# A graph-network kernel with its aggregates, lifts and message layers in two row tiles of 64 rows instead of one of 128

### Which function is being tuned?

```python
def L0(x, adj):                       # k = 0
    m = adj @ x
    return tanh(concat([x, m]) @ W1 + b1) @ W2 + b2
def L1(x, adj):                       # k = 1
    return adj @ (x @ weight) + bias
def L2(x, adj):                       # k = 2, 3, 4
    h = x @ W_embed                   # 64 -> 128 features
    for i in range(3):
        h = relu(adj @ (h @ Wl[i] + bl[i]))
    return h @ W_proj + b_proj        # 128 -> 64 features
def L3(x, adj):                       # k = 5, 6, 7: the same with W0, W1, W2, Wout
    ...
for f in (L0, L1, L2, L3):
    x = layernorm(x + f(x, adj))
```

### What does the change do?

Each matmul of the aggregates, lifts and message layers that contracted 128 rows is split in two of 64 rows, one in the upper and one in the lower half of the array. Two row tiles may not write to the same PSUM bank at a time, so in phase 0 the upper rows of the operands go to the first half of the nodes (one bank) and the lower rows to the second half (the other bank); in phase 1 the two swap banks. At the swap TensorE waits until the last matmuls of phase 0 are finished (`agg_halved`, `lift_halved`, `msg_halved`). Both halves of an aggregate, a lift or a message layer are thus finished only at its end, and they are taken out of PSUM by two engines, the first half by ScalarE and the second by VectorE. A message layer (and a lift) is placed in two parts, with one step of the running aggregate between them; most message layers start at the swap of that aggregate. The aggregate of step 0 moves to another PSUM tile (`messages`, a half of the other graph's `den`). The layers back to 64 features, the aggregates of step 0 and of (1, 1), and the very last aggregate keep their form.

```diff
@@ -50,10 +50,10 @@
 WHOLE_FIRST, BIAS_FIRST = WHOLE_COL["gcn"], BCOL["gcn"]
-DENSE_AT = {(k, s): (6, 22) for k in range(8) for s in range(2)}
-DENSE_AT |= {(0, 0): (4, 6), (0, 1): (5, 12), (7, 1): (6, 6), (1, 0): (4, 4), (1, 1): (6, 6), (4, 0): (8, 8), (4, 1): (8, 8)}
-DENSE_AT |= {(k, s): (8, 15) for k in (2, 5) for s in range(2)}
-DENSE_AT |= {(7, 0): (6, 6), (0, 0): (9, 18)}
+DENSE_AT = {(k, s): (24, 24) for k in range(8) for s in range(2)}
+DENSE_AT |= {(0, 0): (4, 6), (0, 1): (5, 12), (7, 1): (6, 6), (1, 0): (5, 5), (1, 1): (6, 6), (4, 0): (8, 8), (4, 1): (8, 8)}
+DENSE_AT |= {(k, s): (11, 16 + 8 * s) for k in (2, 5) for s in range(2)}
+DENSE_AT |= {(7, 0): (6, 6), (0, 0): (9, 24)}
 LN_OF = {0: 0, 1: 1, 4: 2, 7: 3}
 LIFT_OF = {2: 0, 5: 1}
...
@@ -64,6 +64,7 @@
 NARROW_K = (0, 1, 2, 5)
 ON_RAW = ((0, 0), (0, 1), (1, 1))
 SUMMED_K = (2, 5)
+SHARED_K = (3, 4, 6)
 ORDER = [(k, s) for k in range(8) for s in range(2)]
 PARTS = [(0, HC), (HC, HC + 2), (HC + 2, CH)]
...
@@ -224,6 +228,10 @@
         def n_fill(k, s, h, u):
             return u * (2 * len(FILLS)) + (2 * FILLS.index((k, s)) + h + 1)
+
+        def messages(s):
+
+            return den[1 - s][:, HALF:N]
         def rows(h):
             return slice(h * D, (h + 1) * D)
...
@@ -463,31 +471,29 @@
                     elif not begins(u):
                         act.wait_ge(pre_done[1], n_half(h, u - 1))
                     act.wait_ge(agg_done[s], n_agg(0, h, u))
-                    nc.scalar.activation(node_in[h][rows(h), :], agg[s][rows(h), 0:HALF], ACT.Copy).then_inc(node_in_ready, 1)
+                    nc.scalar.activation(node_in[h][rows(h), :], messages(s)[rows(h), :], ACT.Copy).then_inc(node_in_ready, 1)
             def fill(k, s, u):
-                for h in range(2):
-
-                    if s == 1:
-                        act.wait_ge(lift_done[0], n_lift(k, h, u))
-                    elif k == 5:
-                        act.wait_ge(lift_done[1], n_lift(2, h, u))
-                    act.wait_ge(agg_done[s], n_agg(k, h, u))
-                    nc.scalar.activation(feat_hi[:, cols(h)], agg[s][:, cols(h)], ACT.Copy).then_inc(feat_hi_ready, 1)
-                for h in range(2):
-                    act.wait_ge(feat_hi_ready, n_fill(k, s, h, u))
+                if s == 1:
+                    act.wait_ge(lift_done[0], n_lift(k, 1, u))
+                elif k == 5:
+                    act.wait_ge(lift_done[1], n_lift(2, 1, u))
+                act.wait_ge(agg_done[s], n_agg(k, 1, u))
+                nc.scalar.activation(feat_hi[:, cols(0)], agg[s][:, cols(0)], ACT.Copy).then_inc(feat_hi_ready, 1)
+                act.wait_ge(feat_hi_ready, n_fill(k, s, 1, u))
+                for h in range(2):
                     nc.scalar.activation(feat_mix[rows(1), cols(h)], feat_hi[rows(0), cols(h)].bitcast(F32), ACT.Copy).then_inc(feat_copied, 1)
-            def take_aggregate(k, s, u, halves=range(2)):
+            def take_aggregate(k, s, u):
                 if (k, s) in ON_RAW:
                     act.wait_ge(agg_done[s], n_agg(k, 1, u))
                     nc.scalar.activation(work[s][:, 0:HALF], agg[s][:, 0:HALF], ACT.Copy).then_inc(work_ready[s], 2)
                     return
-                for h in halves:
-                    act.wait_ge(agg_done[s], n_agg(k, h, u))
+                act.wait_ge(agg_done[s], n_agg(k, 1, u))
+                for h in range(1 if k in SHARED_K else 2):
                     nc.scalar.activation(work[s][:, cols(h)], agg[s][:, cols(h)],
                                          ACT.Copy if k == 1 else ACT.Relu).then_inc(work_ready[s], 1)
...
@@ -643,10 +646,20 @@
             def fill(k, s, u):
-                for h in range(2):
-                    dve.wait_ge(feat_hi_ready, n_fill(k, s, h, u))
+                if s == 1:
+                    dve.wait_ge(lift_done[0], n_lift(k, 1, u))
+                elif k == 5:
+                    dve.wait_ge(lift_done[1], n_lift(2, 1, u))
+                dve.wait_ge(agg_done[s], n_agg(k, 1, u))
+                nc.vector.tensor_copy(feat_hi[:, cols(1)], agg[s][:, cols(1)]).then_inc(feat_hi_ready, 1)
+                dve.wait_ge(feat_hi_ready, n_fill(k, s, 1, u))
+                for h in range(2):
                     nc.vector.tensor_tensor(feat_mix[rows(0), cols(h)], agg[s][rows(0), cols(h)],
                                             feat_hi[rows(0), cols(h)].bitcast(F32), ALU.subtract).then_inc(feat_lo_ready, 1)
+
+            def take_half(source, s):
+
+                nc.vector.tensor_scalar(work[s][:, cols(1)], source[s][:, cols(1)], 0.0, None, ALU.max).then_inc(work_ready[s], 1)
             def add_msg_bias(k, s, u):
...
@@ -654,7 +667,7 @@
                 b = BCOL[MSG_W[k]]
                 b_all = bias[:, b:b + HID].unsqueeze(1).to_broadcast([P, HC, HID])
                 for h in range(2):
-                    dve.wait_ge(msg_done[s], n_msg(k, h, u))
+                    dve.wait_ge(msg_done[s], n_msg(k, 1, u))
                     nc.vector.tensor_tensor(node_form(work[s], h), node_form(source, h), b_all, ALU.add).then_inc(msg_biased[s], 1)
                 for h in range(2):
                     split_stat(s, u, k + 1, node_form(work[s], h), h)
...
@@ -762,6 +775,11 @@
                 if k in LIFT_OF:
                     fill(k, s, u)
+                    dve.wait_ge(lift_done[s], n_lift(k, 1, u))
+                    take_half(den, s)
+                elif k in SHARED_K:
+                    dve.wait_ge(agg_done[s], n_agg(k, 1, u))
+                    take_half(agg, s)
                 if k in MSG_OF:
                     add_msg_bias(k, s, u)
                 if k in LN_OF:
...
@@ -834,12 +852,39 @@
             def w(part, name):
                 return part[:, HI_COL[name]:HI_COL[name] + P]
-            def feature_layer(target, terms, h, start=True, stop=True):
-
-                for i, (wt, src) in enumerate(terms):
-                    ins = nc.tensor.matmul(target[:, cols(h)], wt, src[:, cols(h)],
-                                           start=(start and i == 0), stop=(stop and i == len(terms) - 1))
-                return ins
+            def row_tiles(phase):
+
+                return ((0, 0), (1, 1)) if phase == 0 else ((1, 0), (0, 1))
+
+            def lift(k, s, u, phase):
+
+                if phase == 0:
+                    pe.wait_ge(feat_lo_ready, n_fill(k, s, 1, u))
+                    pe.wait_ge(feat_copied, n_fill(k, s, 1, u))
+                else:
+                    pe.wait_ge(lift_halved[s], n_lift(k, 1, u))
+                for i, (wt, src) in enumerate(split_terms(LIFT_W[k])):
+                    for r, h in row_tiles(phase):
+                        ins = nc.tensor.matmul(den[s][:, cols(h)], wt[rows(r), :], src[rows(r), cols(h)],
+                                               start=(phase == 0 and i == 0), stop=(phase == 1 and i == 1))
+                        if i == 1:
+                            ins.then_inc((lift_halved if phase == 0 else lift_done)[s], 1)
+
+            def message(k, s, u, phase):
+
+                target = agg[s] if k in LIFT_OF else den[s]
+                at = WHOLE_COL[MSG_W[k]]
+                if phase == 0:
+                    pe.wait_ge(work_ready[s], n_work(k, 1, u))
+                else:
+                    pe.wait_ge(msg_halved[s], n_msg(k, 1, u))
+                for i in range(HC):
+                    for r, h in row_tiles(phase):
+                        nodes_at = h * HALF + i * P
+                        ins = nc.tensor.matmul(target[:, nodes_at:nodes_at + P], work[s][rows(r), nodes_at:nodes_at + P],
+                                               w_whole[rows(r), at:at + P], start=(phase == 0 and i == 0), stop=(phase == 1 and i == HC - 1))
+                        if i == HC - 1:
+                            ins.then_inc((msg_halved if phase == 0 else msg_done)[s], 1)
             def split_terms(name):
                 return [(w(w_hi, name), feat_hi), (w(w_mix, name), feat_mix)]
...
@@ -941,11 +963,11 @@
                     c, h = divmod(n, 2)
                     if n == 0:
                         pe.wait_ge(x_loaded[s], (u + 1) * 16)
-                        if not begins(u):
-                            pe.wait_ge(work_ready[s], n_work(7, 0, u - 1))
+                        if s == 0 and not begins(u):
+                            pe.wait_ge(msg_biased[1], n_msg(6, 1, u - 1))
                     if c % 2 == 0 and h == 0:
                         pe.wait_ge(raw_loaded[c // 2], (batch(s, u) + 1) * 16)
-                    ins = nc.tensor.matmul(agg[s][rows(h), 0:HALF], x_in[s][:, c, :], raw[:, c, cols(h)],
+                    ins = nc.tensor.matmul(messages(s)[rows(h), :], x_in[s][:, c, :], raw[:, c, cols(h)],
                                            start=(c == 0), stop=(c == CH - 1))
                     if c == CH - 1:
                         ins.then_inc(agg_done[s], 1)
...
@@ -976,23 +998,29 @@
                 else:
```

(68 more changed lines are left out.)

### What does the profiler show before the change?

How to read it: one execution, slowest core, us unless ns; L and a number is a source line. 1 busy time by engine, 2 the same in 40 slices (tenths; PEclk the granted TensorE clock), 3 DMA queues, 4 the chain that set the end, 5 groups by cost and what they waited for, 6 DMA issues and landing times.

```text
span 716.0 us, 9971 instructions
## 1 busy us (share of the span) xinstructions
PE 702.6 (98%) x4230; PEld 533.6 (75%) x4230; DVE 304.9 (43%) x532; ACT 274.7 (38%) x451; POOL 115.4 (16%) x113
## 2 busy tenths in 40 slices
PE   6899999999999999999999999999999999999997
PEld 2368888887656888888665788888855588888886
DVE  4764214324657313331666622242275552134214
ACT  5554213524455412431545432253255442125212
POOL 0262001000336000200036400100023520010000
PEclk9999999999999999999999999999999999999999
DMA  9625000000704200000340700000034000000000
GB/s 342 253 71 210 1 0 1 1 1 5 260 17 183 97 1 1 1 1 0 108 158 16 279 2 1 1 0 1 1 128 141 13 1 0 1 1 1 1 0 31
DMA packets 10396, 41.70 MB, mean 58 GB/s; under 512 B 2416, under 2 KB 2928, under 8 KB 6256
## 3 DMA queue, kind: packets, MB, share of 16 engines
q1 hardware_dynamic: 10352, 41.06, 15.9%
HBM read 38.96 MB, written 2.10 MB: 57 GB/s over the span
## 4 chain that ended last, share of the span: by engine, by line
PE 95%; DMA 3%; DVE 1%; ACT 1%; SPq 0%; issue 0%; DVEq 0%
PE agg L989 69%; PE agg L948 6%; PE agg L866 4%; PE den L866 4%; PE agg L961 4%; DMA raw<-adj_t 3%; PE den L853 3%; PE den L840 2%; PE agg L1006 1%; PE den L879 1%; PE agg L891 1%; PE den L891 0%; DVE a_lo L635 0%; ACT a_hi L456 0%; SPq L300 0%; PE den L1018 0%
## 5 line engine op out<-in xcount | busy, mean ns | idle before, releaser
L989 PE MATMUL agg<-a_hi,stat 128*128 128x512 f32 x1056 | 334.8, 393 | 0.0
L989 PEld LDWEIGHTS agg<-a_hi,stat 128*128 128x128 f32 x1056 | 195.8, 188 | 47.3 <-issue 8.1
L989 PE MATMUL agg<-a_lo,stat 128*128 128x512 f32 x560 | 219.1, 391 | 0.0
L989 PEld LDWEIGHTS agg<-a_lo,stat 128*128 128x128 f32 x560 | 105.1, 188 | 25.0 <-issue 3.2
L491 ACT ACTIVATE work<-agg 128x512 f32<-128x512 f32 x70 | 41.8, 597 | 177.7 <-PE agg L989 177.7
L989 PE MATMUL agg<-a_hi,xstat 128*128 128x512 f32 x256 | 101.1, 395 | 0.0
L989 PE MATMUL agg<-a_lo,xstat 128*128 128x512 f32 x256 | 100.5, 392 | 0.0
L635 DVE TENSOR_TENSOR a_lo<-raw,a_hi 128x2048 fp32r<-128x2048 f32 x32 | 73.0, 2289 | 26.9 <-ACT a_hi L456 26.7
L658 DVE TENSOR_TENSOR work<-den,bias 128x512 f32<-128x512 f32 x32 | 22.2, 692 | 142.1 <-PE den L866 142.1
L415 POOL TENSOR_TENSOR xn<-xn,spare 128x512 f32<-128x512 f32 x16 | 36.0, 2250 | 276.4 <-DVE xstat L641 276.4
L563 ACT ACTIVATE stat<-work 128x512 fp32r<-128x512 f32 x64 | 40.5, 633 | 87.9 <-DVE work L658 87.9
(11 more groups left out here) (86 smaller groups left out, 608.4 us busy)
## 6 DMA issues: line engine op xcount, KB each, us to landing
raw<-adj_t SPq DMA_DIRECT2D x32, 1024.0 KB, 6.7
x_in<-x SPq DMA_DIRECT2D x8, 256.0 KB, 5.6
node_in<-x_feat SPq DMA_DIRECT2D x16, 128.0 KB, 6.4
out<-spare SPq DMA_DIRECT2D x7, 256.0 KB, 2.0
w_whole<-whole SPq DMA_DIRECT2D x1, 352.0 KB, 9.3
bias<-biases SPq DMA_DIRECT2D x1, 352.0 KB, 9.6
work<-weights SPq DMA_DIRECT2D x1, 320.0 KB, 11.9
mk<-mask SPq DMA_DIRECT2D x8, 4.0 KB, 7.2
```

Of the source, the lines that this page charges most:

```text
L989: ins = nc.tensor.matmul(agg[s][:, cols(h)], stationary[:, c, at], src[s][:, c, cols(h)], start=(c == 0 and i == 0), stop=(c == CH - 1 and ...
```

### How long did it take before?

| what | us |
|---|---|
| median of 3 runs | 718.6 |
| the profiled execution's own time | 717.75 |
| its span in the trace | 716.0 |
| TensorE matmul busy | 702.6 (98%) |
| VectorE busy | 304.9 (43%) |
| ScalarE busy | 274.7 (38%) |
| GpSimd busy | 115.4 (16%) |

### What was predicted before the run?

The prediction took TensorE to bound the kernel, mostly by the aggregates. Its sum was 718.6 - 19 (gap hidden) + 8 (waits) = 708 us; it predicted 707 us, range 692 to 735, faster 0.6, same 0.08, slower 0.32.

### Faster or slower?

The edit cost 2.5% of the run time.

| | before | after |
|---|---|---|
| median of the runs, us | 718.7 | 735.88 |
| ratio, 95% interval | | 1.0248, 1.0228 to 1.0269 |
| span of the profiled execution, us | 716.0 | 735.7 |
| TensorE matmul busy | 702.6 (98%) | 721.3 (98%) |
| matmul records | 4230 | 6934 |

The kernel became 17 us slower, 2.5%. The profiled execution after (737.5 us) is 1.6 us above the median. In it TensorE waited 2.3 us for a load from 26.3 us on, and behind that wait, from 28.6 to 32 us, its granted clock was 0.50 (the 1.2 GHz level): the next eight matmul records took 3.63 us, against 1.94 us at full clock in the kernel before, behind a wait of 1.4 us.

What follows compares the result with a forecast made beforehand.

Steps and rivals of the forecast that it cites:

- TensorE bounds the kernel, the aggregates above all: Whole kernel: the chain that ended last lies on TensorE nearly throughout; aggregates at L989 hold 69% of 716 us, 494 us.
- A gap of 13 ns stands between two matmuls of 512 columns: Aggregates: some 13 ns of every 227 are a gap between two matmuls, about 28 us in all.
- Two thirds of that gap is hidden by the other tile, 19 us: Aggregates in two row tiles: one tile's gap hides behind the other tile, winning about 19 us.
- The evidence for that step: Small layers in 64x64 tiles: 17 matmuls take 0.45 us, starting some 14 ns apart, so tiles overlap well.
- Waits at swaps and in the cut layers, 8 us: Added waits: 3 us at some 16 swaps, 5 us at 16 lifts and 32 message layers.
- A bare swap: Swap with no dense layer beside it: about 0.17 us lost at each of some 16, 3 us.
- The new places in the order of work: Places where dense layers start among aggregate matmuls: the prediction's sum has no term for them.
- The strongest way to the other side: Aggregates: gap paid per matmul in turn, 240 ns a pair, 28 us more, about 750 us; slower overall 0.32.
- Later evacuation mostly off the chain: Taking both halves out of PSUM later: mostly ends off the chain, with no time added in the sum.

### Why was the prediction wrong?

It forecast 707 us, a gain of 12; the kernel took 735.9, ratio 1.0248. **The main cause: the waits at the bank swaps and the late weight loads behind them cost 12.7 us, and nothing was won against them.** With row tiles that never swap banks and never wait (as many matmuls in the same places; the upper rows' products with the second half of the nodes and the lower rows' with the first are left out) the kernel took 723.2 us. Another 3 us came from a dense layer placed inside a pair of column tiles: with the place moved by one matmul the kernel took 732.1 us. With both taken away it took 720.3 us, 0.2 to 0.6% above before. The medians of the kernel before differ by up to 1.5 us between the sessions; by the ratios to it the three savings are 11.9, 3.0 and 15.0 us.

- *TensorE bounds the kernel, the aggregates above all.* Right: 98% busy before and after, and the chain that ended last lies on it.
- *A gap of 13 ns stands between two matmuls of 512 columns.* Right: in the kernel before, matmuls of 512 columns start 227 ns apart and those of 256 columns 120 ns apart, which leaves 13 ns at either length.
- *Two thirds of that gap is hidden by the other tile, 19 us.* This is the step that failed. A pair of 64-row matmuls starts every 227 ns, as one 128-row matmul did, and a lone 64-row tile with nothing beside it also starts every 227 ns. Both tiles have their gaps at the same time, so the second tile comes free but shortens nothing.
- *The evidence for that step*, matmuls of the 64x64 layers that start 14 ns apart, was misread. The single starts in the trace before come in groups of four, some 7 ns apart, one for each of the four tiles, and the groups follow each other after 58 ns. Starts of different tiles lie close together because the tiles run side by side; the distance that counts lies between two matmuls on the same tile.
- *Waits at swaps and in the cut layers, 8 us.* Right in kind, too small: 12.7 us. A bare swap was priced at 0.17 us, the time by which a result comes after the next start, 3 us in all. It delays the next start by 0.25 us, and the start behind that by another 0.10, since the weight load behind the wait can't run ahead under the matmuls before it. Sixteen of them at 0.35 to 0.39 us make about 6 us; a run whose aggregates had one row tile and no wait took 729.0 us, 6.9 us less than the change. The rest, 6.8 us where 5 were forecast, lies inside the 16 lifts and 32 message layers, 0.13 and 0.15 us each, where one aggregate step is too short to hide the wait.
- *The new places in the order of work.* Put at nothing, without a reason. For the layer behind (1, 0) the place went from 4 to 5 matmuls of an aggregate that runs in pairs of column tiles. The fifth matmul and the last one then ran without a partner, which cost 0.78 us in each of four pairs of graphs.
- *The strongest way to the other side*, a gap paid per matmul, 240 ns a pair, about 750 us (its own terms add up to 755). It did not happen either: a pair starts every 227 ns, and the loss came from waiting and not from streaming.
- *Later evacuation mostly off the chain.* Right for the most part: the matmuls' waits for ScalarE and VectorE are as before. But the weight loads of eight message layers wait for VectorE to take the lift before them out of PSUM, and these layers take 0.16 us longer, 1.3 us in all. This is read from the trace; no run took it away.

That a swap is needed at all has its reason in a rule of the Trainium skill, TensorEngine Tiling (Array Packing), Gotcha 1: different row tiles can't use the same PSUM bank at once, and software must order them. No run here broke it. What the order costs, the runs show: 12.7 us.

A uniform form had its worth: with lifts and message layers back in whole 128-row pieces among the 64-row aggregates the kernel took 746.3 us, since each trip from 64 to 128 rows and back costs about 0.4 us, more than the wait inside the cut layer (0.15 us).

### What carries over to other kernels?

Splitting a full 128-row contraction in two row tiles streamed no faster here: before it is tried, compare the distance of two starts on the same tile with the time that the columns need, and ask whether the second tile changes that distance. A semaphore wait of TensorE for its own last matmul cost more than the latency it waited for (0.35 us against 0.17), because the weight load behind it is late as well; put independent work of the same form behind that matmul, which hid the swap wherever a message layer stood there. Keep inserted layers at even places among paired tiles and in the form of their neighbours. Look at the waits of the weight loads too: those for another engine show there and not among the matmuls' own.

### What did the runs show of the hardware that was not expected?

- Matmuls of 512 columns, each with a new weight load, start 227 ns apart at the full granted clock, whether of 64 rows alone, of 64 rows beside another tile, or of 128 rows; those of 256 columns start 120 ns apart.
- Going from 64-row matmuls to 128-row ones and back costs about 0.4 us per trip (13.09 against 12.68 us for the same stage). The first weight load of the new form starts only after 0.35 us of idle time, where within one form it starts 0.23 us ahead of its matmul.
- Tearing one pair of float32 column tiles costs 0.78 us: a matmul without a partner takes two records of 0.43 us, as long as a pair.
